# Group-norm attention, fp32 in two halves: GpSimd's lower halves of PV's weights without the wait for the first coefficients

### What does this kernel compute?

```python
h = group_norm(x, gn_w, gn_b)            # 32 groups of 16 channels, eps 1e-5
qkv = einsum("bchw,oc->bohw", h, qkv_w) + qkv_b
q, k, v = split(qkv, 3)                  # each (b, 1024, 512)
attn = softmax(q @ k.T / sqrt(512))
h = attn @ v
return x + einsum("bchw,oc->bohw", h, proj_w) + proj_b
```

### What does the change do?

GpSimd's wait for the last of the first batch's coefficients, which stood ahead of its lower halves of t = 1, is taken out. The six operations keep their order, their operands and their own waits for the upper halves.

```diff
             nc.gpsimd.tensor_tensor(parts[:, :, 1], bqkv[:, :], parts[:, :, 0].bitcast(F32),
                                     ALU.subtract).then_inc(bqkv_lod, 1)
             for t in range(POOL_TILES):
-                if t == 1:
-                    pool.wait_ge(first_coef, FIRST_COEFS)
                 weight_lo(pool, ws_lod_pool, 1, t)
```

### Where does the old version spend its time?

One profiled execution on the slowest core, in us unless ns is written; L12 is line 12 of the kernel. 1 busy time (PEld: TensorE's weight loads), 2 busy tenths in 40 slices (PEclk: granted clock), 3 DMA queues, 4 the chain that ended last, 5 costly groups with the idle time before them and its releaser, 6 DMA issues.

```text
span 1975.8 us, 29006 instructions
## 1 busy us (share of the span) xinstructions
PE 1963.4 (99%) x9904; PEld 1676.0 (85%) x9904; DVE 1645.7 (83%) x2368; ACT 1002.9 (51%) x1525; POOL 280.5 (14%) x308
## 2 busy tenths in 40 slices
PE   8999999999999999999999999999999999999999
PEld 6788888888888888888888888888888888888887
DVE  8797887978879798796988979788797887979868
ACT  6564454554545455454644546445454454545542
POOL 2030110201102020120201103011020110202001
PEclk9999999999999999999999999999999999999999
DMA  5324415243152522425234252441524315252232
GB/s 203 134 86 144 160 33 202 80 172 131 43 191 85 202 96 89 144 91 196 96 117 144 79 192 90 143 158 33 202 80 167 135 39 195 85 202 96 83 110 75
DMA packets 72699, 246.93 MB, mean 125 GB/s; under 512 B 13536, under 2 KB 13536, under 8 KB 64480
## 3 DMA queue, kind: packets, MB, share of 16 engines
q1 hardware_dynamic: 72544, 246.57, 35.0%
q0 software_dynamic: 128, 0.01, 0.0%
HBM read 205.53 MB, written 40.96 MB: 125 GB/s over the span
## 4 chain that ended last, share of the span: by engine, by line
PE 95%; DVE 3%; DMA 0%; ACT 0%; issue 0%; SPq 0%; DVEq 0%; ACTq 0%
PE ps L432 32%; PE ps L433 32%; PE ps L434 32%; DMA xs_b<-in_x 0%; DVE st L1144 0%; DVE h_lo L379 0%; DVE acc L1155 0%; DVE v_lo L1181 0%; DVE wm_lo L580 0%; DVE g_lo L1066 0%; DVE pt_lo L1162 0%; SPq L465 0%; ACT g_hi L822 0%; DVE bn L276 0%; DVE ws_lo L518 0%
## 5 line engine op out<-in xcount | busy, mean ns | idle before, releaser
L432 PE MATMUL ps<-pt_hi,v_hi 128*128 128x512 f32 x1024 | 398.7, 389 | 0.3 <-DVE pt_lo L1162 0.3
L433 PE MATMUL ps<-pt_lo,v_hi 128*128 128x512 f32 x1024 | 398.6, 389 | 0.0
L434 PE MATMUL ps<-pt_hi,v_lo 128*128 128x512 f32 x1024 | 398.3, 389 | 0.0
L432 PE MATMUL ps<-g_hi,h_hi 128*128 128x512 f32 x896 | 348.9, 389 | 1.3 <-DVE g_lo L1066 0.6
L434 PE MATMUL ps<-g_hi,h_lo 128*128 128x512 f32 x896 | 348.6, 389 | 0.0
L433 PE MATMUL ps<-g_lo,h_hi 128*128 128x512 f32 x896 | 348.6, 389 | 0.0
L434 PE MATMUL ps<-pv_hi,h_lo 128*128 128x256 f32 x896 | 253.6, 283 | 0.0
L433 PE MATMUL ps<-pv_lo,h_hi 128*128 128x256 f32 x896 | 253.6, 283 | 0.0
L432 PE MATMUL ps<-pv_hi,h_hi 128*128 128x256 f32 x896 | 253.5, 283 | 0.0
L1348 POOL PARTITION_ALL_REDUCE tot<-acc x32 | 70.4, 2199 | 1129.8 <-DVE acc L1138 1129.8
L432 PEld LDWEIGHTS ps<-pt_hi,v_hi 128*128 128x128 f32 x1024 | 192.3, 188 | 40.2 <-DVE pt_lo L1162 0.7
(11 more groups left out here) (153 smaller groups left out, 3401.7 us busy)
## 6 DMA issues: line engine op xcount, KB each, us to landing
res<-in_x SPq DMA_DIRECT2D x31, 1024.0 KB, 5.2
wm_hi<-wm_keep SPq DMA_DIRECT2D x15, 1792.0 KB, 7.2
wm_lo<-wm_keep SPq DMA_DIRECT2D x15, 1792.0 KB, 11.1
pv_hi<-pv_keep SPq DMA_DIRECT2D x15, 1792.0 KB, 7.2
pv_lo<-pv_keep SPq DMA_DIRECT2D x15, 1792.0 KB, 11.1
xs_b<-in_x SPq DMA_DIRECT2D x17, 1024.0 KB, 5.0
xs_a<-in_x SPq DMA_DIRECT2D x16, 1024.0 KB, 4.7
ob<-in_x SPq DMA_DIRECT2D x15, 1024.0 KB, 7.0
```

The lines of the kernel that those rows point to most:

```text
L432: nc.tensor.matmul(ps[:, bank, cs], lh, rh, start=first, stop=False, skip_group_check=seeded)
L433: nc.tensor.matmul(ps[:, bank, cs], lh, rl, start=False, stop=False, skip_group_check=seeded)
L434: return nc.tensor.matmul(ps[:, bank, cs], ll, rh, start=False, stop=last, skip_group_check=seeded)
```

### What were the times without the change?

| | |
|---|---|
| time, median of 3 runs | 1978.5 us (1977.52 to 1978.75) |
| time of the profiled execution | 1977.62 us |
| its span in the trace | 1975.8 us |
| TensorE matmul (PE) busy | 1963.4 us, 99% |
| VectorE (DVE) busy | 1645.7 us, 83% |
| ScalarE (ACT) busy | 1002.9 us, 51% |
| GpSimd (POOL) busy | 280.5 us, 14% |
| chain that ended last, by engine | PE 95%, DVE 3% |

### What was expected?

VectorE's path was taken to bound the first 35 us, with TensorE having about no slack there. A delay of 3.6 us less about 0.4 us summed to +3.2 us, predicting 1981.7 us, range 1979.3 to 1984.2 us.

### What happened to the run time?

The kernel needs nearly the same time, 0.26% more.

| | before | after |
|---|---|---|
| time, median of 10 runs | 1977.88 us (1977.44 to 1978.75) | 1983.58 us (1981.59 to 1983.99) |
| time of the profiled execution | 1977.62 us | 1983.99 us |
| its span | 1975.8 us | 1982.2 us |
| mean granted clock of TensorE, share of 2.4 GHz | 1.000 | 0.998 |

The ratio is 1.0026, 95% interval 1.0019 to 1.0034: slower by 5.7 us, and in the two profiled executions all of it lies in the first 41 us of the span. Before, the first product of batch 0 started at 29.03 us; after, at 32.89 us. The number of TensorE's matmuls (9904) and the 389 ns that one takes in the later stages are what they were.

A forecast was written before the change was run, and what follows sets the result against it.

The forecast's parts named there:

- likeliest class: Whole kernel: time within 0.2% of before, chance 0.62; slower 0.35, faster by over 0.2% 0.03.
- Earlier lower halves buy nothing: Before the first product: nothing waits for GpSimd's halves, the last ending at 30.13 us, so finishing them earlier gains nothing.
- VectorE waits for the running GpSimd operation: First batch's coefficient chain: operations with two SBUF operands, or that tensor_scalar, wait for GpSimd; 3.6 us of delay.
- the sum: Whole kernel: 3.6 us of chain delay less about 0.4 us given back by ws_lo, +3.2 us.
- The strongest way to the other side: Coefficient chain: only the two tensor_scalars wait, about 1 us, mended by 0.4 us; 1979.1 us, no chance given.
- The delay goes through to the end: After the chain: all later work shifts along, since TensorE is busy 99% of the span; +3.2 us.
- TensorE's clock after the pause: At the first product: TensorE idling over 3 us may lower its granted clock, about 2 us more, beyond the sum.
- the case with the fall: Whole kernel: +3.2 us plus about 2 us for TensorE's lowered clock, 1983.7 us; no chance given.

### Why was the prediction right in its range and wrong in its likeliest class?

**The main cause.** GpSimd's four moved operations of 1.27 us each ran beside VectorE's chain of tiny operations for the first batch's coefficients and held it up by 3.5 us in the profiled execution; TensorE, whose next product in order needs those coefficients, paused for 3.3 us, and then ran at half clock (1.2 GHz) for some 6 us, which cost another 2.6 us. These two make 6.1 of the 6.4 us by which that execution's span is longer than the one before the change; the medians of ten executions each are 5.7 us apart, 1977.88 against 1983.58 us.

**Earlier lower halves buy nothing.** Forecast so, and so it is: TensorE waited for none of them before, and the product that reads the halves of t = 1 still followed its neighbours without a gap. The prediction read TensorE as running without a pause up to the first product; in the trace before it had waited 0.51 us for ScalarE at 22.23 us, which leaves the argument as it is.

**VectorE waits for the running GpSimd operation.** Forecast as four waits (dmean and dsq, the group means' deviation and its square; the second group scaling; the rsqrt guess) and 3.6 us; the trace shows four new waits of 0.8 to 1.1 us, with the first Newton step in place of the second scaling, less the half microsecond by which the first scaling waits less than before: 3.5 us. In a second profiled execution of the changed kernel (1981.78 us) the four were the forecast ones and the chain grew by 2.8 us, so the sum was right in kind and its size depends on where the chain meets GpSimd's operations. Reductions, transposes and bn_stats ran beside GpSimd untouched, and operations that read PSUM too (0.68 us beside GpSimd before, 0.68 us without it after). With the wait put back for the third pair alone, only the scaling, dmean and dsq were held up, and the kernel took 1978.86 us, +1.1 us. The Trainium skill, on the page "SBUF — State Buffer", section "Who interferes with whom", says that a VectorE instruction with two SBUF inputs, or a tensor_scalar in a two-port mode, contends with a GpSimd instruction that reads SBUF, that whoever issues first holds the shared ports for the whole instruction while the other waits, and that reductions never contend on this chip. The trace agrees: dsq took 1.22 us beside GpSimd and 0.17 us without it, the reductions 0.17 to 0.19 us in both; which mode the tensor_scalars ran in, no run here shows.

**The strongest way to the other side**, that only the two tensor_scalars wait and the time stays at 1979.1 us, did not come true: the two-input dmean, dsq and Newton step waited as well.

**The delay goes through to the end.** Forecast as +3.2 us: the chain's 3.6 us, less 0.4 us that VectorE's own lower half of PV's weights gives back by no longer waiting for GpSimd. In each of the six other traces, compared with the one before the change, the second product of batch 0 starts later by as much as the span is longer, to within 0.1 us. The give-back was 0.3 us where the wait was taken from the second pair alone. A delay made by VectorE itself, with seven more bn_stats ahead of the chain and a pause that was broken in two (the coefficients came 3.6 us later in its trace, 0.7 us of that by a later start of the statistics), gave 1981.07 us, +3.35 us, with no fall of the clock in its profiled execution; and the one execution of the changed kernel with a mean clock of 1.000 took 1980.76 us, +3.1 us. So the sum was about right for what it counted.

**The step that failed: TensorE's clock after the pause.** The prediction priced it at about 2 us and left it out of the sum, as something that "may" come; that put the point at 1981.7 us and "within 0.2%" at 0.62; the measured 0.26%, interval 0.19 to 0.34%, lies just above that. The time lies in the range since the range reached to 1984.2 us, past the case with the fall (1983.7 us). By the mean clock the fall came in full in 12 of 17 executions (0.998; 1983.3 us and more). The other five had 0.999 or 1.000 and took 1980.8 to 1982.1 us, and the one of them that was profiled had a shorter stretch at half clock, which cost 1.3 us. (A mean of 0.999 does not by itself show a fall: with a product moved into the pause, the profiled execution had 0.999 and a clock of 1.00 from 28 to 45 us.) In full it cost 2.6 us: the changed kernel's trace has 13 matmuls some 0.43 us apart behind the pause, in place of 0.23 us. Two experiments show that the pause does it. With one product of TensorE moved into the pause and GpSimd left as the change has it, the clock stayed at 1.00 there and the kernel took 1980.28 us, at most 1980.82 us. With the chain delayed by VectorE's own additional work, GpSimd's operations clear of the chain and TensorE's pause in one piece of 3.55 us, the clock fell too, and the kernel took 1982.39 us. The prediction's own case with the fall in it, 1983.7 us, lay 0.1 us from the median, but 0.6 us of that is luck: it started from 1978.5 us, a median of three, where ten executions gave 1977.88 us. As differences, 3.2 us without the fall and 5.2 us with it stand against 5.7 us.

**Open.** Why a pause of about the same length costs 2.6 us in one trace and 1.3 us in two others is not settled here; the half clock is there from the first matmul behind a pause of 3.31 us, and sets in four to six matmuls later behind pauses of 3.53 and 3.55 us, where it also lasted a shorter time.

### What carries over to other kernels?

A wait that looks like mere caution may be keeping an idle engine off a busy one's path: before taking it out, list what the other engine does in the stretch into which the work moves, and which of its operations have grown in the trace beside such work. A tiny operation that takes 1.2 us in place of 0.2 us, and ends just behind another engine's, is that sign. And where a delay makes TensorE pause in one piece for as long as here (3.3 us and more, where 2.25 us left the clock alone), put the matmuls at half clock behind it into the sum, or fill the pause with a product that is ready, which took back 3.1 of the 5.7 us here.

### What did the runs show of the hardware?

The waiting goes both ways. Before the change, GpSimd's last lower half took 2.29 us in place of 1.3 us, while VectorE's h_lo (the lower half of the first product's input, two operands in SBUF), started 0.08 us before it, took its usual 1.22 us (27.76 to 28.98 us):

```profile
27.84 2.29 POOL L518 TENSOR_TENSOR ws_lo<-raw,ws_hi 128x512 fp32r<-128x512 f32 x1
```

And the two engines take turns, one operation at a time: after the change, with four GpSimd operations in a row (5.06 us for four, against 5.05 us where no such VectorE operation ran beside them), VectorE got one tiny operation in at the end of each of the last three (at 19.35, 20.59 and 21.85 us), and GpSimd was hardly longer for it. A step of a chain of tiny operations that has to wait so pays up to a whole GpSimd operation, 0.5 to 1.1 us here. Seven bn_stats beside four such GpSimd operations took 4.24 us, 0.61 us each, and 4.24 us too in the run in which GpSimd was idle for most of them. And what a pause of 3.3 to 3.5 us does to TensorE's clock differs between executions of one and the same kernel: the mean granted clock from 28 to 45 us was 0.80 in the execution of 1983.99 us and 0.90 in that of 1981.78 us, while pauses of 2.25 us, of 1.49 and 1.28 us, and of 2.27 and 0.25 us left it at 1.00.
